# Attention kernel: setup work moved between ScalarE, VectorE and TensorE, and image writes reordered

### Which function is being tuned?

```python
def _L0_attn_ref(x, Wq, bq, Wk, bk, Wv, bv, Wo, bo, alpha, phi, temperature, gamma, beta):
    # 16 heads of 8 features, B = 16, L = 512
    q = (x @ Wq.T + bq).reshape(B, L, H, hd).transpose(0, 2, 1, 3)
    k = (x @ Wk.T + bk).reshape(B, L, H, hd).transpose(0, 2, 1, 3)
    v = (x @ Wv.T + bv).reshape(B, L, H, hd).transpose(0, 2, 1, 3)
    sim = jnp.einsum('bhid,bhjd->bhij', q, k) / jnp.sqrt(jnp.asarray(hd, x.dtype))
    sim = sim / (jnp.abs(temperature)[0] + 0.1)
    scores = jnp.zeros_like(sim)
    for fi, freq in enumerate([31.0, 37.0, 41.0, 43.0, 47.0]):
        a = alpha[:, fi][None, :, None, None]
        p = phi[:, fi][None, :, None, None]
        scores = scores + a * jnp.sin(TWO_PI * sim / freq + p)
    w = jax.nn.sigmoid(scores)
    w = w / (jnp.sum(w, axis=-1, keepdims=True) + 1e-10)
    out = jnp.einsum('bhij,bhjd->bhid', w, v)
    out = out.transpose(0, 2, 1, 3).reshape(B, L, D) @ Wo.T + bo
    mu = jnp.mean(out, axis=-1, keepdims=True)
    var = jnp.mean(jnp.square(out - mu), axis=-1, keepdims=True)
    return (out - mu) / jnp.sqrt(var + 1e-05) * gamma + beta

def _L0_ffn_ref(x, weight, aux_weight1, aux_weight2, bias):
    return jnp.tanh(x @ weight @ aux_weight1 @ aux_weight2 + bias)

x = x + 0.5 * _L0_ffn_ref(_layernorm(x), ...)
x = x + _L0_attn_ref(_layernorm(x), ...)
x = x + 0.5 * _L0_ffn_ref(_layernorm(x), ...)
```

### What does the change do?

TensorE runs extra 128x128 matmuls in its setup waits (9, 3, 8 and 3 of them). Row 2's statistics and norm move from row 0's additions into the setup. For row 0, ScalarE writes the high parts of keys and queries, the two negated key parts, and the rounded parts of the first pair's last two frequencies; before, VectorE wrote all of these. The second pair's high parts are sent when they are ready, ahead of its low parts and of the constants of the image. Row 1's split on VectorE comes before the copy of row 2's transposed x1. Both parts of row 1's image are written behind the load of row 0's last pair.

```diff
@@ -231,6 +231,7 @@
         x_qps = sem("first_pair_queries_in_psum")
         x_take = sem("first_pair_biased")
         x_m = sem("first_pair_rounded")
+        x_hi = sem("first_pair_last_frequencies_rounded")
         x_k = sem("first_pair_keys_ready")
         x_q = sem("first_pair_queries_ready")
 
@@ -276,6 +277,8 @@
         b_xq = sem("b_q_biased")
         b_v = sem("b_v_copied")
         b_step = sem("b_vector_split_step")
+        b_hi0 = sem("b_first_high_parts_ready")
+        b_neg0 = sem("b_first_negated_keys_ready")
         b_img = [sem(f"b_image_written_{part}") for part in range(HALVES)]
         b_img0 = [sem(f"b_first_image_queries_written_{part}") for part in range(HALVES)]
         b_img0k = [sem(f"b_first_image_keys_written_{part}") for part in range(HALVES)]
@@ -395,6 +398,7 @@
         PAIR_DMAS = 6
         FIRST_DMAS, FIRST_KEY_DMAS = 20, 12
         FIRST_PAIRS = 2
+        ACT_ROUNDS = 3
         KEY_STEPS = 4
         QUERY_IMAGE, KEY_IMAGE = 3, 6
         LAST = B - 1
@@ -512,24 +516,26 @@
                                      q_const[HD * h:HD * (h + 1), :, :].rearrange("r f l -> r (f l)")).then_inc(b_first, 16)
                         sp.dma_start(kt[to, pair, a, :].bitcast(F32), k_const[0:HD, c, :]).then_inc(b_first, 16)
 
-            def first_pair_queries(pair):
+            def first_pair_queries(pair, tile, places):
 
                 for c in range(2):
-                    for at, t in ((0, q_hi), (1, q_lo), (2, q_hi)):
+                    for at in places:
                         for a in range(2):
                             h = 2 * pair + a
                             to = P // 2 * a + R * c + HD * at
                             sp.dma_start(qt[to:to + HD, pair, :, :].bitcast(F32).rearrange("r f l -> r (f l)"),
-                                         t[HD * h:HD * (h + 1), :, :].bitcast(F32).rearrange("r f l -> r (f l)")).then_inc(b_first, 16)
+                                         tile[HD * h:HD * (h + 1), :, :].bitcast(F32).rearrange("r f l -> r (f l)")).then_inc(b_first, 16)
 
             sp.wait_ge(s_ones, 5)
             sp.wait_ge(s_staged, 3)
             first_pair_constants(1)
+            sp.wait_ge(b_hi0, 1 + NF)
+            first_pair_queries(1, q_hi, (0, 2))
+            sp.wait_ge(b_step, SPLIT_STEPS)
+            first_pair_queries(1, q_lo, (1,))
             sp.dma_start(q_d[:, 3 * HD:R].rearrange("h r f l -> h r (f l)"), q_const.rearrange("p f l -> p (f l)")).then_inc(b_cst, 16)
             for c in range(2):
                 sp.dma_start(k_d[:, c, 3 * HD:R, :], k_const[:, c, :]).then_inc(b_cst, 16)
-            sp.wait_ge(b_step, SPLIT_STEPS)
-            first_pair_queries(1)
             write_queries(0, 0)
             sp.wait_ge(b_cst, IMAGE_CONSTS * 16)
             sp.wait_ge(b_img0[0], QUERY_IMAGE * 16)
@@ -690,9 +696,18 @@
         def _(pe):
             one = ones[0:1, 0:P]
 
+            def keep_warm(n, bank, square):
+
+
+                for _ in range(n):
+                    nc.tensor.matmul(ps[:, bank, 0:P], square, square, start=True, stop=True)
+
+            pe.wait_ge(s_ones, 1)
+            keep_warm(9, 5, ones[:, :])
             pe.wait_ge(s_ident, 16)
             pe.wait_ge(s_w1, 16)
             nc.tensor.transpose(ps[:, 0, 2 * P:3 * P], wnat[:, 4, :], ident).then_inc(s_wps, 1)
+            keep_warm(3, 5, ones[:, :])
             pe.wait_ge(s_wqk, 32)
             pe.wait_ge(s_cst, 16)
             for n in range(2):
@@ -775,7 +790,9 @@
             spread_tables()
             pe.wait_ge(s_wsb, 5)
             first_feed_forward(1, 0)
+            keep_warm(8, 4, ident)
             first_transposes(0, 2, 2)
+            keep_warm(3, 4, ident)
             pe.wait_ge(f_c[0], 2)
             pe.wait_ge(s_setup, 1)
             for part in range(2):
@@ -888,12 +905,6 @@
                     mm = nc.tensor.matmul(ps[:, BK_Y + part, P * t:P * (t + 1)], o_sb[side, half, at:at + P],
                                           wo_rows[side, half, :], start=False, stop=(half == 1 and t + 1 == TP * (part + 1)))
                 return mm
-
-            def keep_busy(n):
-
-
-                for _ in range(n):
-                    nc.tensor.matmul(ps[:, BK_WARM, 0:P], ident, ident, start=True, stop=True)
 
             def beside_first_half(b, s, first, further):
 
@@ -1045,11 +1056,11 @@
             pick_rows(1, BK_PICK)
             for part in range(PARTS):
                 fill_bias(BK_A + part, 1)
-            keep_busy(4)
+            keep_warm(4, BK_WARM, ident)
             pe.wait_ge(t_on, 2)
             for part in range(PARTS):
                 project_rows(1, part).then_inc(t_y, 1)
-            keep_busy(16)
+            keep_warm(16, BK_WARM, ident)
             for part in range(PARTS):
                 pe.wait_ge(t_n, part + 1)
                 for t in range(TC)[tokens(part)]:
@@ -1082,9 +1093,16 @@
             def beta_rows():
                 return gb_bc[:, 1:2, :].to_broadcast([P, TC, D])
 
-            for k in range(2):
-                for r in range(FIRST):
-                    first_rstd(r, k)
+            def rstd_x(n):
+
+                pool.wait_ge(a_xvar, n + 1)
+                nc.gpsimd.tensor_tensor(rs_x[:, :], var_x[:, :], mhalf[:, 0:TC], ALU.pow).then_inc(a_xrs, 1)
+
+            for r in range(FIRST):
+                first_rstd(r, 0)
+            rstd_x(0)
+            for r in range(FIRST):
+                first_rstd(r, 1)
 
             def first_image_keys(part):
 
@@ -1096,6 +1114,7 @@
                                        k_sp[rows_p, n_k, :].bitcast(F32)).then_inc(b_img0k[part], 16)
 
             pool.wait_ge(b_step, KEY_STEPS)
+            pool.wait_ge(b_neg0, 2)
             for a in range(2):
                 h = 2 + a
                 for c in range(2):
@@ -1118,15 +1137,9 @@
                         pool.dma_start(k_d[heads, c, HD * at:HD * (at + 1), :],
                                        k_sp[rows_p, n_k, :].bitcast(F32)).then_inc(b_img[part], 16)
 
-            def rstd_x(n):
-
-                pool.wait_ge(a_xvar, n + 1)
-                nc.gpsimd.tensor_tensor(rs_x[:, :], var_x[:, :], mhalf[:, 0:TC], ALU.pow).then_inc(a_xrs, 1)
-
             pool.wait_ge(b_first, FIRST_DMAS * 16)
-            first_image_keys(0)
-            rstd_x(0)
-            first_image_keys(1)
+            for part in range(HALVES):
+                first_image_keys(part)
             pool.wait_ge(s_gb, 1)
             for r in range(FIRST):
                 pool.wait_ge(f_n[r], 2)
@@ -1138,6 +1151,8 @@
 
                     pool.wait_ge(b_ld[1], (b + 1) * PAIRS_HALF * PAIR_DMAS * 16)
                     alone(pool, "pool")
+                    if first:
+                        write_image(1, 0)
                     write_image(b + 1, 1)
                 if more:
                     rstd_x(b + 1)
@@ -1156,9 +1171,6 @@
                 if projected:
                     pool.wait_ge(c_xvar, b)
                     nc.gpsimd.tensor_tensor(rs_x2[:, :], var_x2[:, :], mhalf[:, 0:TC], ALU.pow).then_inc(c_xrs, 1)
-                if first:
-                    pool.wait_ge(b_ld[0], PAIRS_HALF * PAIR_DMAS * 16)
-                    write_image(1, 0)
 
             row(0, True, True, False, first=True)
             with pool.Fori(1, LAST - FIRST) as b:
@@ -1222,8 +1234,24 @@
             act.activation(xq_x, ps[:, BK_A, :], ACT.Identity, bias=bqk_x[:, 0:1]).then_inc(x_take, 1)
             act.wait_ge(b_kps, 1)
             act.activation(xk[:, :], ps[:, BK_B, :], ACT.Identity, bias=bqk[:, 1:2]).then_inc(b_xk, 1)
+            act.wait_ge(b_xk, 1)
+            act.activation(k_sp[:, 0, :], xk[:, :], ACT.Copy).then_inc(b_hi0, 1)
+
+            def negate(n):
+
+                act.activation(k_sp[:, 2 + n, :].bitcast(F32), k_sp[:, n, :].bitcast(F32), ACT.Copy, scale=-1.0).then_inc(b_neg0, 1)
+
+            act.wait_ge(b_hi0, 1)
+            negate(0)
             act.wait_ge(b_qps, 1)
             act.activation(xq[:, :], ps[:, BK_A, :], ACT.Identity, bias=bqk[:, 0:1]).then_inc(b_xq, 1)
+            act.wait_ge(b_xq, 1)
+            for f in range(NF):
+                act.activation(q_hi[:, f, :], xq[:, :], ACT.Copy, scale=s_f[:, f:f + 1]).then_inc(b_hi0, 1)
+            act.wait_ge(b_step, KEY_STEPS)
+            negate(1)
+            for f in range(ACT_ROUNDS, NF):
+                act.activation(rounded[:, f, :].bitcast(F32R), xq_x, ACT.Copy, scale=lo_x[:, f:f + 1]).then_inc(x_hi, 1)
 
             act.sem_inc(b_sin, SET_CREDIT)
 
@@ -1348,6 +1376,20 @@
 
                 return nc.vector.tensor_scalar(dst, mv_var, EPS, None, ALU.add)
 
+            def x_spread(b):
+
+                dve.wait_ge(a_x, (b + 1) * 16)
+                stats(st_x, xa).then_inc(a_xst, 1)
+                dve.wait_ge(a_xst, b + 1)
+                moments(mv_x, st_x).then_inc(a_xmv, 1)
+                dve.wait_ge(a_xmv, b + 1)
+                guard(var_x[:, :], mv_x[:, :, 1]).then_inc(a_xvar, 1)
+
```

(53 more changed lines are left out.)

### Where does the old version spend its time?

How to read it: one execution, slowest core, us unless ns; L and a number is a source line. 1 busy time by engine, 2 the same in 40 slices (tenths; PEclk the granted TensorE clock), 3 DMA queues, 4 the chain that set the end, 5 groups by cost and what they waited for, 6 DMA issues and landing times.

```text
span 2934.1 us, 31216 instructions
## 1 busy us (share of the span) xinstructions
PE 2139.7 (73%) x8523; PEld 1090.8 (37%) x8523; DVE 2739.0 (93%) x2394; ACT 2881.0 (98%) x2110; POOL 259.6 (9%) x373
## 2 busy tenths in 40 slices
PE   6767777777777777777777777777777777767676
PEld 4334333343333343333443333433334333334333
DVE  8999999999999999999999999999999999999787
ACT  6999999999999999999999999999999999999996
POOL 3010101001010000001000010010100101000000
PEclk8999999999999999999999999989999999999998
DMA  5475445564455654455644556544556445565331
GB/s 126 101 165 115 95 104 124 118 138 91 108 111 107 139 111 94 109 117 125 126 94 105 119 111 131 117 92 103 124 118 138 91 108 108 108 139 104 87 70 26
DMA packets 100755, 323.91 MB, mean 110 GB/s; under 512 B 37935, under 2 KB 39734, under 8 KB 78278
## 3 DMA queue, kind: packets, MB, share of 16 engines
q1 hardware_dynamic: 71574, 239.12, 33.5%
q0 software_dynamic: 28704, 84.04, 16.8%
q10 hardware_dynamic: 432, 0.20, 0.0%
HBM read 215.72 MB, written 101.84 MB: 108 GB/s over the span
## 4 chain that ended last, share of the span: by engine, by line
ACT 62%; issue 21%; DVE 9%; PE 5%; ACTq 1%; SPq 1%; DMA 1%; DVEq 0%; POOL 0%; POOLq 0%
ACT sins L1249 47%; ACT acc L1270 12%; DVE acc L1650 8%; PE ps L812 3%; ACT L1270 1%; ACT L1249 1%; ACTq L1247 1%; SPq L498 0%; PE ps L729 0%; PE ps L820 0%; PE ps L734 0%; SPq L522 0%; ACT hc L1286 0%; DMA kt<-k_image 0%; ACT wa L1293 0%
## 5 line engine op out<-in xcount | busy, mean ns | idle before, releaser
L1249 ACT ACTIVATE sins<-ps 128x1536 f32<-128x1536 f32 (+1 forms) x1728 | 2304.7, 1523 | 14.6 <-DVE acc L1650 8.0
L812 PE MATMUL ps<-qt,kt 128*128 128x512 f32 x5120 | 1669.9, 435 | 553.3 <-ACT sins L1249 511.8
L1650 DVE SCALAR_TENSOR_TENSOR acc<-acc,ratio,sins 128x2048 f32<-128x2048 f32 x768 | 1750.8, 2347 | 0.1
L812 PEld LDWEIGHTS ps<-qt,kt 128*128 128x128 f32 x5120 | 842.5, 191 | 1288.2 <-ACT sins L1249 1160.3
L1650 DVE SCALAR_TENSOR_TENSOR acc<-sins,ratio 128x2048 f32<-128x2048 f32 x256 | 593.9, 2341 | 113.0 <-ACT sins L1249 112.7
L1270 ACT ACTIVATE acc<-acc 128x2048 f32<-128x2048 f32 x255 | 465.4, 1899 | 0.4
L820 PE MATMUL ps<-acc,v_s 128*32 128x512 f32 x2296 | 311.7, 661 | 127.9 <-ACT acc L1270 124.8
L820 PEld LDWEIGHTS ps<-acc,v_s 128*32 128x32 f32 x2296 | 60.0, 120 | 344.4 <-ACT acc L1270 208.9
L1115 POOL DMA_DIRECT2D q_image<-q_hi x60 | 34.7, 579 | 1447.6 <-DMA kt<-k_image 1404.0
L740 PE MATMUL ps<-hTa,wqk 128*128 128x256 f32 x120 | 49.4, 529 | 93.9 <-DVE xk L1449 93.9
L1118 POOL DMA_DIRECT2D k_image<-k_sp x180 | 100.3, 564 | 3.9 <-issue 3.9
(11 more groups left out here) (170 smaller groups left out, 715.2 us busy)
## 6 DMA issues: line engine op xcount, KB each, us to landing
qt<-q_image SPq DMA_DIRECT2D x504, 320.0 KB, 5.9
q_image<-q_hi POOLq DMA_DIRECT2D x60, 640.0 KB, 12.7
kt<-k_image SPq DMA_DIRECT2D x252, 128.0 KB, 6.8
k_image<-k_sp POOLq DMA_DIRECT2D x186, 128.0 KB, 15.9
q_image<-q_lo POOLq DMA_DIRECT2D x30, 640.0 KB, 12.9
xc<-x_scratch SPq DMA_DIRECT2D x16, 256.0 KB, 2.7
hT<-hTa SPq DMA_DIRECT2D x15, 256.0 KB, 2.4
oT_scratch<-o_sb SPq DMA_DIRECT2D x240, 16.0 KB
```

Source lines behind the costliest of these rows:

```text
L812: mm = nc.tensor.matmul(ps[:, (s % SETS) * BANKS_SET + i, :], kt[:, slot, a, P * kb:P * (kb + 1)], qt[:, slot, f, :], start=True, stop=True)
L1249: act.activation(ring[:, at:at + hi - lo, :], ps[:, bank:bank + hi - lo, :], ACT.Sin, scale=-TWO_PI_DOWN).then_inc(b_sin, 1)
L1650: ins = nc.vector.scalar_tensor_tensor(out=acc[:, unit, :], in0=before, scalar=ratio[:, h, f - 1:f], in1=sins[:, m % SINS, :], op0=ALU.mul ...
```

### How fast was the old version?

| what | value |
|---|---|
| median of three runs | 2936.1 us (2934.5 to 2936.69) |
| the profiled execution | 2936.19 us, span 2934.1 us |
| TensorE (PE) busy | 2139.7 us (73%) |
| VectorE (DVE) busy | 2739.0 us (93%) |
| ScalarE (ACT) busy | 2881.0 us (98%) |
| GpSimd (POOL) busy | 259.6 us (9%) |
| sines (ACT, L1249) | 1728 operations, 2304.7 us |
| sigmoids (ACT, L1270) | 255 of 128x2048, 465.4 us |
| additions (DVE, L1650) | 1024 operations, 2344.7 us |
| granted TensorE clock, 0 to 26 us | 0.87 |
| granted TensorE clock, 26 to 40 us | 1.00 |
| granted TensorE clock, 40 to 52 us | 0.72 |

### Faster or slower?

New time over old: 1.0033, so close to no change.

| what | before | after |
|---|---|---|
| median of eight runs | 2936.39 us (2933.6 to 2938.05) | 2945.91 us (2942.22 to 2950.48) |
| ratio after / before | | 1.0033, 95% interval 1.0024 to 1.0043 |
| profiled execution; span | 2936.19 us; 2934.1 us | 2945.81 us; 2944.0 us |
| ScalarE (ACT) busy | 2881.0 us (98%) | 2887.1 us (98%) |
| VectorE (DVE) busy | 2739.0 us (93%) | 2736.6 us (93%) |

The change was forecast to save 7 us and costs 9.5 us. ScalarE's waits between 24 and 240 us, in the view of waits, answer to the earlier trace rows: the two waits for VectorE of about 4 us have gone, and waits for TensorE have come.

A forecast was written before the change was run, and what follows sets the result against it. The prediction took ScalarE, busy 98% of the span, as the bound from the first sine on: 8.0 + 2.0 - 4.4 = 5.6 us, plus some 2 near 187 us, together about 7.5 less new waits, giving 2929 us, range 2925.5 to 2933.5.

The forecast's parts named there:

- a late first pair: Start of row 1: its first pair comes late because its image is written last; with other losses, about 2940 us.
- a gain of 5.6 us: Row 0, ScalarE: 8.0 us of VectorE waits plus 2.0 of TensorE waits vanish, less 4.4 for the later first sine.
- first sine later: Row 0's setup: ten added ScalarE operations, about 0.58 us each, move the first sine from 29.1 to 33.5 us, 4.4 lost.
- waits for VectorE: ScalarE, 26 to 240 us: 8.0 us of waits for VectorE's additions, almost all in two of about 4 us, should vanish.
- waits for TensorE, first half: ScalarE before 82 us: most of about 2.3 us of waits for angles from TensorE should vanish, counted as 2.0 us.
- waits for TensorE, second half: ScalarE near 187 us: with both image parts written behind the last pair's load, some 2 of about 2.3 us come back.
- a little for new waits: ScalarE's path: an unsized deduction for new waits from the total gain of about 7.5 us.
- VectorE's relief: Row 0: VectorE loses about 4 us of work, first addition near 37.6 not 41.6; row 2's statistics and norm, 4.5, leave additions.
- the second pair: Row 0: the second pair's queries leave earlier and should not hold the angles at 51.5 us.

### Why was the prediction wrong?

The forecast was 2929 us, faster by 7; the measured median is 2945.91 us, against 2936.39 us before.

**The main cause: row 1's image was written too late.** The step that failed is the price of this move: the prediction counted some 2 us of gain for writing both parts of row 1's image (its queries and keys in DRAM) behind the load of row 0's last pair, and nothing for the load of row 1's first pair, which reads the first part. The 2 us did come back: ScalarE's waits near 187 us, 2.25 us before, are gone. But the move delayed the first part of the image from 159.35 to 180.31 us, and with it the load of row 1's first pair from 186.92 to 202.38 us. This load runs beside the writes of the second part in both kernels, and needed 19.9 us before and 20.3 us after from its issue to TensorE's first matmul. TensorE waited 16.16 us, its projections and products queued up behind the pair, and ScalarE waited 8.18 us at the start of row 1. With the first part alone written at its old place, the changed kernel took 2937.81 us, 8.1 us less. With the late write put alone into the kernel before, it took 2942.75 us against 2936.88 (interval of the ratio 0.9998 to 1.0033), with a ScalarE wait of 7.48 us. With the second part's writes left out, the changed kernel took 2938.23 us: the load needed only 9.1 us, and ScalarE did not wait at the start of row 1. So it takes both, a late start and a load slowed by writes, and the change brought the first. The prediction named a late first pair, with other losses, as a way to about 2940 us, but gave it no size of its own: it never compared the pair's landing with its need. The trace of before had that: TensorE already waited 1.24 us for this load, until 206.80 us, so there was no slack on TensorE for a write 21 us later.

**The forecast of row 0, a gain of 5.6 us, was wrong too.** After its 222 us the changed kernel was 0.9 us behind instead of ahead. Its terms, in the profiled executions:

| term | forecast | measured |
|---|---|---|
| first sine later | +4.4 | +5.64 (29.09 to 34.73) |
| waits for VectorE | -8.0 | -6.9 (8.0 to 1.1) |
| waits for TensorE, first half | -2.0 | +4.6 (2.35 to 6.94) |
| waits for TensorE, second half | -2 | -2.25 (2.25 to 0) |
| wait at the start of row 1 | 0 | +8.18 |
| sum | -7.6 | +9.3; spans +9.9 |

The forecast rounded its sum to 7.5 and took off a little for new waits.

- *The delay of the first sine* was undersized by 1.2 us. ScalarE's copy of the second transposes moved from 19.32 to 20.62 us, and its ten operations of 128x512 ahead of the first sine took 0.63 to 0.66 us each, not 0.58. In the trace eight of the extra matmuls (3.38 us) and row 2's norm on VectorE (1.11 us) stand ahead of those transposes, but no run takes either away alone, and with all 23 extra matmuls left out the copy came still later, at 21.51 us.
- *VectorE's relief came, but not for all the reasons given*: the two waits of about 4 us vanished. But its first addition came at 39.52 us, not at 37.6, and the second only at 44.07 us, as both now waited for the later sines. And row 2's norm was priced at the 3.05 us that it took among the additions; in the setup it took 1.11 us. GpSimd's additions had run beside it, and now ran beside VectorE's additions, two of which took 6.63 us for 4.60, so some 2 of those 3 us stayed where they were.
- *TensorE's waits were expected to vanish and nearly tripled.* The forecast looked at the second pair, which came in time, and not at the third. That pair's load was issued at 68.97 us instead of 62.37, since the constants of the image, sent at 27.95 us before, now left at 43.89 us, ahead of and beside the image's queries; ScalarE waited 5.72 us. With the constants sent early again (and the first part of row 1's image at its old place), the kernel took 2935.26 us, 2.5 us less than with that part put back alone, and this wait was 2.72 us. So the constants are a part of it; what makes up the rest stays open.
- *ScalarE's ten operations lose.* In the kernel of 2935.26 us, giving them back to VectorE saved 3.0 us more, or 2.3 us when each is set against its own round's median of before (2932.22 us, 0.9986 of before, interval 0.9977 to 0.9995). They remove 4.2 us of waits for VectorE, and pay with a first sine 4.1 us later and 3.6 us of new waits for TensorE, the longest ahead of the second and third pairs (1.34 and 2.72 us), whose transfers did not come early enough.
- *The extra matmuls* neither win nor lose: without them the kernel of 2935.26 us took the same. They cut the first projections from 3.73 to 1.99 us and brought the first sine 1.8 us forward, but by the end of row 0 only 0.6 us of this was left.

### What carries over to other kernels?

Before a transfer is moved later, find who reads its result next, and compare its landing with the need: TensorE's idle time of 1.24 us for this load in the trace of before says that its slack was zero. On an engine that keeps program order, price a late operand by the work queued behind it, not by its own length: 16 us were hidden under sigmoids, and the backlog still cost 8 us. Work moved onto the engine that bounds the kernel must remove more waiting from it than its own length, and the waits must not come back for another reason, here a transfer.

### What did the runs show of the hardware that was not expected?

- **A load beside writes from another engine's queue takes twice as long.** TensorE could start on the six transfers of a pair, four of 320 KB and two of 128 KB, 20.3 us after their first issue beside the nine writes of an image part (19.9 us in the kernel before), and 9.1 us after it without them. SyncE's issue itself was held: 10.40 us for four transfers against 1.70 us.
- **VectorE's work is slower while GpSimd adds.** This is read from overlaps; no run takes GpSimd's additions away. In the changed kernel GpSimd adds beta to two 128x512 tiles beside VectorE's 128x2048 additions. The two took 2.9 and 3.3 us, against 1.40 us for such an addition at 128.76 us, and VectorE's two additions beside them took 6.63 us, where 4.60 us is usual:

```profile
56.75 6.63 DVE L1696 SCALAR_TENSOR_TENSOR acc<-acc,ratio,sins 128x2048 f32<-128x2048 f32 x2
```

```profile
55.04 6.19 POOL L1146 TENSOR_TENSOR acc<-acc,gb_bc 128x512 f32<-128x512 f32 x2
```

Before the change the same two additions of GpSimd ran from 61.38 us, beside row 2's norm on VectorE: it took 3.05 us there (from 62.59 us), and 1.11 us in the changed kernel's setup:

```profile
61.38 3.65 POOL L1133 TENSOR_TENSOR acc<-acc,gb_bc 128x512 f32<-128x512 f32 x2
```

```profile
15.86 1.11 DVE L1371 TENSOR_SCALAR wa<-xa,mv_x,rs_x 128x128 f32<-128x128 f32 x4
```

- **The record of the granted clock need not fit the durations.** Without the extra matmuls it says 1.00 from 16 to 30 us, yet eight matmuls of 128x256 took 3.73 us from 22.19 us and eight more took 2.07 us from 25.76 us. The durations were believed.
